# Reordering the selective scan of a fused two-layer block: late convolutions, more products on GpSimd, scores ahead of the last sum

## What was changed

- Two of the four convolutions, with their activations, are placed behind the first chunk; the second chunk is placed behind the broadcasts of the first four steps. The last two gate tiles and the table loads of ScalarE are arranged around this.
- In pass one GpSimd multiplies every second step by B and not every fourth. There are three buffers for that product and two for the copy it reads; the new ones lie in the tile of the context, which is now loaded after the last scan.
- ScalarE squares the first four pieces, summing the rows in the same instruction, and evacuates the first transposes of the feed-forward and of the pieces.
- The heads are placed two steps earlier against the scans. Pieces 4 to 7 and the second batch's norm are placed around the last scans, and the low halves of the last four Wq tiles (L1417) among the first heads. Wq is loaded in two halves.

```diff
+DB = 3
+UC = 2
 def by_pool(n):
-    return n % 4 == 3 and n < STEPS - 4
+    return n % 2 == 1 if n < ST else n % 4 == 3 and n < STEPS - 4
+def evac_by_act(name, k):
+    return k < {"f_xqT": 1, "f_hT": 2, "piece_T": 4}[name]
+def squares_by_act(p):
+    return p < 4
 def before_heads(pos):
-    return 6.1 + (pos - 66) * 0.36
+    return 6.1 + (pos - 64) * 0.36
 # TensorE's order
-    ("chunk", 1, -1.9)
+    ("chunk", 1, 0.6)
-    ("piece", 4, 60), ("piece", 5, 61.5), ("piece_T", 4, 63.6), ("piece_T", 5, 65.9), ("yT", 2, 65.6), ("yT", 3, 65.8)
+    ("piece", 4, 64.75), ("yT", 2, 65.6), ("yT", 3, 65.7), ("piece", 5, 66.0), ("piece_T", 4, 67.3), ("piece", 6, 67.2),
+    ("piece_T", 5, 68.6), ("piece", 7, 68.4)
 # GpSimd's order
-    *[("wq_lo", k, 63.95 + .05 * (k - 4)) for k in range(4, 8)]
+    ("f_stat", 1, 63.95), ("f_norm", 1, 64.9), ("piece", 4, 65.5), ("piece_pow", 4, 66.2), ("scores", 0, 66.7), ...
+    *[("wq_lo", k, 70.2 + 2.78 * (k - 4)) for k in range(4, 8)]
 # plan
-            yield before_heads(n - 1.15), "pool_dbu", n
+            yield before_heads(n - 1.65), "pool_dbu", n
 # TensorE
             conv(1, 0)
-            conv(0, 1)
 ...
             chunk(0)
+            conv(0, 1)
             conv(1, 1)
             B_proj(0)
 # ScalarE, start
+            u_out(0)
+            z_out(range(0, 3))
+            u_out(1)
+            z_out(range(3, 6))
             act.preload_act_table_set("natural_log_exp_and_others")
 ...
             soft_relu(0)
-            B_out(0)
+            act.preload_act_table_set("silu_and_others")
+            z_out(range(6, 8))
             for part in range(4):
                 soft_hi(part)
+            u_out(2)
+            u_out(3)
+            act.preload_act_table_set("natural_log_exp_and_others")
+            B_out(0)
             C_out(0)
 # ScalarE, piece
+                if squares_by_act(p):
+                    for a in range(GRP):
+                        last = act.activation(psq[p % 2][:, a * P:a * P + P], ps[:, 6, a * P:a * P + P], ACT.Square,
+                                              accum_out=rr[:, p % 4, a:a + 1])
 # VectorE, scan
-                dve.tensor_tensor_scan(hb[n % HB], dA[n % 3], dBu[n % 2], 0.0, ALU.mult, ALU.add)
+                dve.tensor_tensor_scan(hb[n % HB], dA[n % 3], dBu[n % DB], 0.0, ALU.mult, ALU.add)
 # GpSimd, product by B
-                pool.wait_ge(s["scan_done"], n - 1)
+                if n >= DB:
+                    pool.wait_ge(s["scan_done"], n - DB + 1)
-                pool.tensor_tensor(dBu[n % 2], ucopy, Bs[hf], ALU.mult)
+                pool.tensor_tensor(dBu[n % DB], ucopy[pool_steps(n) % UC], Bs[hf], ALU.mult)
```

More of the change, by code:

```diff
@@ L86 @@
 END = 16 * B + 10.2
+def evac_by_act(name, k):
+    return k < {"f_xqT": 1, "f_hT": 2, "piece_T": 4}[name]
+def squares_by_act(p):
+    return p < 4
 def before_heads(pos):
-    return 6.1 + (pos - 66) * 0.36
+    return 6.1 + (pos - 64) * 0.36
 FIRST_ORDER = {
-    "pe": [("B", 1, 9.6), ("C", 1, 9.7), ("chunk", 1, -1.9), ("chunk", 2, 10.6), ("chunk", 3, 21.2),
+    "pe": [("B", 1, 9.6), ("C", 1, 9.7), ("chunk", 1, 0.6), ("chunk", 2, 10.6), ("chunk", 3, 21.2),
            *[("G", g, 32.6 + .9 * g) for g in range(4)],
@@ L99 @@
            ("c_lnT", 0, 52.6), ("piece", 2, 53.7), ("c_lnT", 1, 55.6), ("piece", 3, 56.7), ("piece_T", 2, 57.5), ("piece_T", 3, 58.9),
-           ("piece", 4, 60), ("piece", 5, 61.5), ("piece_T", 4, 63.6), ("piece_T", 5, 65.9), ("yT", 2, 65.6), ("yT", 3, 65.8)],
+           ("piece", 4, 64.75), ("yT", 2, 65.6), ("yT", 3, 65.7), ("piece", 5, 66.0), ("piece_T", 4, 67.3), ("piece", 6, 67.2),
+           ("piece_T", 5, 68.6), ("piece", 7, 68.4)],
     "act": [("abs", 1, -0.6), ("expm", 1, 0.4), ("onep", 1, 1.4), ("ln", 1, 2.4), ("relu", 1, 2.6),
@@ L111 @@
             ("f_up", 0, 42.3), ("f_square", 0, 43.4), ("f_up", 1, 45.3), ("f_square", 1, 46.4),
-            ("c_lnT", 0, 53.1), ("piece", 2, 54.6), ("c_lnT", 1, 56.1), ("piece", 3, 57.6), ("piece", 4, 60.6), ("piece", 5, 62.1),
+            ("c_lnT", 0, 53.1), ("piece", 2, 54.6), ("c_lnT", 1, 56.1), ("piece", 3, 57.6), ("piece", 4, 65.2), ("piece", 5, 66.5), ("piece", 6, 67.6),
+            ("piece", 7, 68.9), ("f_xqT", 0, 40.8), ("f_hT", 0, 48.1), ("f_hT", 1, 51.2),
+            ("piece_T", 0, 47.1), ("piece_T", 1, 49.9), ("piece_T", 2, 58.1), ("piece_T", 3, 59.4),
             *[("wq_hi", k, 62.7 + .05 * (k - 4)) for k in range(4, 8)]],
@@ L122 @@
             ("c_stat", 1, 53.2), ("c_lnT", 0, 53.6), ("c_xn", 1, 54.5), ("piece", 2, 56.2), ("c_lnT", 1, 56.5), ("piece_T", 2, 58.1),
-            ("piece", 3, 58.6), ("piece_T", 3, 59.4), ("piece", 4, 61.7), ("piece", 5, 63.3), ("piece_T", 4, 65.5), ("piece_T", 5, 66.3),
-            ("y_out", 3, 65.3), ("y_gate", 3, 65.4), ("x1", 2, 66.2), ("x1", 3, 66.4)],
+            ("piece", 3, 58.6), ("piece_T", 3, 59.4), ("f_norm", 1, 64.6), ("f_quant", 1, 65.9), ("piece", 4, 65.95), ("piece", 5, 67.2),
+            ("piece_T", 4, 67.6), ("piece", 6, 68.5), ("piece_T", 5, 68.9), ("piece", 7, 69.6),
+            ("y_out", 3, 65.3), ("y_gate", 3, 65.4), ("x1", 2, 65.8), ("x1", 3, 65.85)],
     "pool": [*[("wk_lo", g, 29.6 + .8 * g) for g in range(4)], *[("wq_lo", k, 40.3 + 1.1 * k) for k in range(4)],
@@ L127 @@
              ("f_peak", 0, 44.6), ("f_peak", 1, 47.6), ("c_stat", 0, 50.5), ("c_stat", 1, 53.3), ("piece", 2, 55.5), ("piece_pow", 2, 56.7),
-             ("piece", 3, 58.2), ("piece_pow", 3, 59.3), ("piece", 4, 61.3), ("piece_pow", 4, 62.3), ("piece", 5, 62.8), ("piece_pow", 5, 64.3),
-             *[("wq_lo", k, 63.95 + .05 * (k - 4)) for k in range(4, 8)]],
+             ("piece", 3, 58.2), ("piece_pow", 3, 59.3), ("f_stat", 1, 63.95), ("f_norm", 1, 64.9), ("piece", 4, 65.5), ("piece_pow", 4, 66.2),
+             ("scores", 0, 66.7), ("piece", 5, 66.8), ("piece_pow", 5, 67.4), ("piece", 6, 68.2), ("piece_pow", 6, 68.8), ("piece", 7, 69.0), ("piece_pow", 7, 69.9),
+             *[("wq_lo", k, 70.2 + 2.78 * (k - 4)) for k in range(4, 8)]],
 }
@@ L271, in build @@
         wdt = work[:, 3584:4096].rearrange("p (k e) -> p k e", k=2)
-        dBu = [work[:, 4096 + HALF * i:4096 + HALF * (i + 1)] for i in range(2)]
+        late = ctxn[:, :, :].rearrange("p i c -> p (i c)")
+        dBu = [work[:, 4096 + HALF * i:4096 + HALF * (i + 1)] for i in range(2)] + [late[:, 0:HALF]]
         hb = [work[:, 5120 + HALF * i:5120 + HALF * (i + 1)] for i in range(HB)]
         hC = [work[:, 6656 + HALF * i:6656 + HALF * (i + 1)] for i in range(HC)]
-        ucopy = work[:, 8704:9216]
+        ucopy = [work[:, 8704:9216], late[:, HALF:2 * HALF]]
         def past_first(a):
@@ L298, in build @@
         w2q = w12q[:, 1, :].rearrange("p (k o) -> p k o", k=FT0)
-        Wqr = stage[:, 0:4096].rearrange("p (g k n) -> p g k n", g=4, k=2)
+        Wqr = [a.rearrange("p (g k n) -> p g k n", g=2, k=2) for a in (stage[:, 0:2048], cstage[:, 0:2048])]
         Wkr = cstage[:, 0:2048]
@@ L331, in build @@
         s = {}
-        for name in ("ld_ctxT ld_wc ld_x ld_sel ld_xp ld_small ld_w ld_ctxn ld_wq ld_wk ld_wo ld_wv ld_moe0 ld_moe1 ld_moe2 "
+        for name in ("ld_ctxT ld_wc ld_x ld_sel ld_xp ld_small ld_w ld_ctxn ld_wq ld_wq2 ld_wk ld_wo ld_wv ld_moe0 ld_moe1 ld_moe2 "
                      "ld_moe3 ld_esel ld_out dve_chain "
@@ L335, in build @@
                      "ld_dt wdt_mm wdt_evac bc_evac pre_done dabs drelu dexp done_1p dln dcorr ddelta dhi_done dlo_done "
-                     "wabs wsum_done iw_done wq_step wq_done nacol_done gate_done "
+                     "wabs wsum_done iw_done wq_step wq_done nacol_done gate_done gkq_done "
                      "dbc_done ubc_done exp_done dbu_done ucopied dbu_pool scan_done hc_done nsum_done yevac yg_done yT_done x1_done "
@@ L364, in _ @@
             sp.dma_start(wraw[1], d["w2"]).then_inc(s["ld_w"], 16)
-            sp.dma_start(ctxn[:, :, :], d["ctx"].rearrange("b (h p) c -> p (b h) c", p=P)).then_inc(s["ld_ctxn"], 16)
             sp.dma_start(gw[:, :, :], d["gw"]).then_inc(s["ld_ctxn"], 16)
@@ L374, in _ @@
             sp.wait_ge(s["wq_done"], 1 + QUANT // 3)
-            sp.dma_start(stage[:, 0:4096], d["Wq"]).then_inc(s["ld_wq"], 16)
+            sp.dma_start(stage[:, 0:2048], d["Wq"][:, 0:2048]).then_inc(s["ld_wq"], 16)
+            sp.wait_ge(s["wkl"], 4)
+            sp.dma_start(cstage[:, 0:2048], d["Wq"][:, 2048:4096]).then_inc(s["ld_wq2"], 16)
+            sp.wait_ge(s["scan_done"], STEPS)
+            sp.dma_start(ctxn[:, :, :], d["ctx"].rearrange("b (h p) c -> p (b h) c", p=P)).then_inc(s["ld_ctxn"], 16)
             sp.wait_ge(s["x2_done"], NT)
@@ L454, in _ @@
             pe.wait_ge(s["wabs"], 2)
-            pe.wait_ge(s["u_done"], 3)
-            pe.matmul(ps[:, 1, 0:2], ones[:, :], wsum[:, :], start=True, stop=True).then_inc(s["wsum_done"], 1)
+            pe.wait_ge(s["u_done"], 1)
+            pe.matmul(ps[:, 0, 0:2], ones[:, :], wsum[:, :], start=True, stop=True).then_inc(s["wsum_done"], 1)
             C_proj(0)
```

(96 more changed lines are left out.)

## The program it belongs to

```python
# layer 0: selective scan over ctx, gated by a norm of x
u = silu(causal_conv(in_proj(ctx)) + conv_b)
delta = softplus(dt_proj(dt_lo) + dt_b)            # dt_lo, B, C: projections of u
state = state * exp(delta * A) + (delta * u) * B   # one step per token, 16 states a channel
y = (sum_n state * C + D * u) * silu(z)            # z = layernorm(x)
x = x + tanh(g) * y
x = x + tanh(g) * ffn(layernorm(x))                # ternary weights, int8 rows, gelu twice
# layer 1: cross-attention of 16 heads to ctx with normed q and k, then 8 experts, top 2, and a shared one
x = x + tanh(g) * (softmax(rms(q) @ rms(k).T / sqrt(128)) @ v @ Wo)
x = x + tanh(g) * moe(layernorm(x))
```

## Where the time went without the edit

| | before |
|---|---|
| median of three runs | 709.61 us |
| the profiled execution | 711.6 us, span 709.8 us |
| TensorE busy | 614.4 us (87%) |
| VectorE busy | 510.5 us (72%) |
| GpSimd busy | 401.8 us (57%) |
| ScalarE busy | 355.0 us (50%) |
| scans (L1081) | 64, 1211 ns each, first at 42.3 us, last at 219.6 us |

### Profiler output for the unedited kernel

How to read it: one execution, slowest core, us unless ns; L and a number is a source line. 1 busy time by engine, 2 the same in 40 slices (tenths; PEclk the granted TensorE clock), 3 DMA queues, 4 the chain that set the end, 5 groups by cost and what they waited for, 6 DMA issues and landing times.

```text
span 709.8 us, 9386 instructions
## 1 busy us (share of the span) xinstructions
PE 614.4 (87%) x2894; PEld 456.9 (64%) x2900; DVE 510.5 (72%) x1059; ACT 355.0 (50%) x720; POOL 401.8 (57%) x384
## 2 busy tenths in 40 slices
PE   4678687866687688999999899999999989999996
PEld 3433344523344466877778678788888767877785
DVE  4478899889986768786898869976876475444322
ACT  2667876647132493448635485355445552333331
POOL 1036578677489566777768777677856222222222
PEclk9979999978898899999999999999999999999998
DMA  9600011000000000000000000200000100210001
GB/s 318 250 1 1 0 59 60 0 0 1 0 0 1 0 1 0 1 1 1 2 0 1 1 2 1 89 2 1 1 0 1 55 35 26 64 46 24 1 0 60
DMA packets 8064, 19.68 MB, mean 28 GB/s; under 512 B 1416, under 2 KB 4872, under 8 KB 7248
## 3 DMA queue, kind: packets, MB, share of 16 engines
q1 hardware_dynamic: 7936, 18.73, 7.5%
q0 software_dynamic: 80, 0.36, 0.2%
HBM read 18.04 MB, written 1.05 MB: 27 GB/s over the span
## 4 chain that ended last, share of the span: by engine, by line
PE 41%; DVE 17%; issue 6%; POOL 3%; ACT 3%; POOLq 0%; DVEq 0%; ACTq 0%
PE ps L391 15%; PE ps L726 6%; PE ps L609 5%; PE ps L634 5%; PE ps L645 4%; DVE hs L1243 3%; DVE rr L1215 2%; PE ps L621 2%; PE ps L597 2%; PE ps L712 1%; ACT work L909 1%; POOL work L1407 1%; DVE stage L1237 1%; DVE stage L1235 1%; DVE work L1259 1%
## 5 line engine op out<-in xcount | busy, mean ns | idle before, releaser
L909 ACT ACTIVATE work<-ps,hs,rq 128x256 f32<-128x256 f32 x128 | 71.1, 559 | 112.4 <-DVE hs L1248 110.2
L1407 POOL TENSOR_TENSOR work<-work,bcz 128x512 f32<-128x512 f32 x64 | 82.2, 1294 | 54.6 <-DVE work L1081 54.6
L1483 POOL TENSOR_TENSOR rK<-work,rK 128x512 fp32r<-128x512 f32 (+1 forms) x28 | 36.0, 1287 | 96.3 <-ACT rK L957 96.3
L464 PE MATMUL ps<-work,nwin 128*128 128x512 f32 x128 | 74.6, 671 | 12.5 <-DVE stage L1087 9.0
L1452 POOL TENSOR_TENSOR work<-work 128x512 f32<-128x512 f32 x64 | 66.6, 1041 | 25.1 <-ACT work L902 24.8
L1081 DVE TENSOR_TENSOR_SCAN work<-ps,work 128x512 f32<-128x512 f32 x64 | 76.9, 1211 | 4.8 <-ACT ps L809 4.7
L391 PE MATMUL ps<-rA 128*128 128x512 f32 (+1 forms) x304 | 78.9, 393 | 1.1 <-DVE x L1264 1.1
L1472 POOL TENSOR_TENSOR work<-work,hs 128x512 f32<-128x512 f32 x64 | 66.7, 1043 | 11.8 <-DVE hs L1253 11.8
L645 PE MATMUL ps<-G,work 128*128 128x256 f32 x256 | 67.6, 387 | 4.3 <-DVE work L1259 4.0
L1243 DVE TENSOR_REDUCE hs<-ps 128x2 f32<-128x512 f32 x64 | 43.9, 686 | 37.5 <-PE ps L609 37.1
L634 PE MATMUL ps<-work,ctxn 128*128 128x256 f32 x256 | 67.3, 386 | 0.0
(11 more groups left out here) (221 smaller groups left out, 1367.4 us busy)
## 6 DMA issues: line engine op xcount, KB each, us to landing
bcz<-in_moe SPq DMA_DIRECT2D x14, 384.0 KB, 3.0
stage<-in_w SPq DMA_DIRECT2D x2, 1024.0 KB, 8.9
G<-in_Wo SPq DMA_DIRECT2D x1, 2048.0 KB, 10.5
stage<-in_Wq SPq DMA_DIRECT2D x1, 2048.0 KB, 7.8
x<-in_x SPq DMA_DIRECT2D x1, 1024.0 KB, 7.5
cstage<-in_Wk SPq DMA_DIRECT2D x1, 1024.0 KB, 4.6
work<-in_WvT SPq DMA_DIRECT2D x1, 1024.0 KB, 6.7
out<-work SPq DMA_DIRECT2D x4, 256.0 KB, 2.2
```

The source lines that it names most:

```text
L464: pe.matmul(ps[:, Y_BANK, :], nwin[:, P - CH - CH * jj:2 * P - CH - CH * jj], hC[n % HC], start=(jj == 0), stop=(jj == JT - 1)).then_inc(s ...
L909: act.activation(Pb[n % 4][:, qt, :], ps[:, n % 2, qt * S:qt * S + S], ACT.Exp, bias=hs[:, n % 4, 2 + qt:3 + qt], scale=rq[:, (n // GRP) % ...
L1407: pool.tensor_tensor(hC[n % HC], hb[n % HB], Cs[hf], ALU.mult).then_inc(s["hc_done"], 1)
```

## Measured

The edit saved 1.4% of the run time.

The changed kernel takes 700.1 us (median of four runs, 697.74 to 701.28) against 709.82 us for the kernel before beside it: 9.7 us less, a ratio of 0.9857 (95% interval 0.9828 to 0.9887). The profiled execution took 700.18 us, with a span of 698.1 us. The profiled execution before, 711.6 us, lies 1.8 us above its median, so the two traces are further apart (11.7 us of span) than the medians.

The account below looks back on a forecast made before the run. Up to the heads the scans, 64 made in order by VectorE, were taken to bound the kernel, with early gains reaching the end. Start 5, pass one 3, pass two 5, behind the last scan 6: 19 us, so 690.5 us, between 680 and 702.

Parts of the forecast that it names:

- pass two: Second pass of scans: seven evacuations and four reductions move to ScalarE, four squares leave GpSimd; 5 us counted of some 7.5.
- The start: Up to the first scan: reordered convolutions, second chunk and broadcasts should bring the first scan about 5 us earlier.
- Pass one: First pass of scans: eight more products go from VectorE to GpSimd, 5.5 us off VectorE, of which 3 us counted.
- Behind the last scan: Chain after the scans: four GpSimd subtractions (5.38 us) go between the first heads, scores start earlier; 6 us counted.
- scores ahead of the last sum: Behind the last scan, scores start before the last sum; part of the 6 us counted there.
- The way to the slower side: GpSimd holds pass one's scans longer than VectorE gains, late squares and subtractions stall first heads: 714 us; slower given 0.06.

## Review

### Why the prediction was right in its direction, and twice too large

The forecast was 690.5 us, between 680 and 702, a sum of 19 us from four places; 9.7 us came, within the range and near its slow end. That it fell inside owes much to the width of the range. One term was about right, two were too large, and the stretch of the fourth became longer instead of shorter.

**The main cause of the gain: pass two, relieved by ScalarE.** The forecast counted 5 us for seven evacuations (copies out of PSUM) and four row sums taken off VectorE. With evacuations and squares put back alone the kernel took 705.77 us, some 5.5 us more than the changed kernel, and pass two, 101.12 us long before and 90.64 in the changed kernel, took 97.15 us. The size was right; the reason given, VectorE's busy time, is only part of it. With the squares and row sums alone back, pass two was already 94.85 us long. The rest of the mechanism is a wait: with a square on GpSimd behind a product by C, VectorE sat 2.69 us ahead of one row sum, and two neighbouring scans were 5.62 us apart; with the square on ScalarE 3.39. ScalarE had the room: before, it was busy 4.75 of the 20 us from 180 to 200 us. The Trainium skill, page "ScalarE: Activation LUTs", section "Rules for kernel authors", gives relu, max, min, add and mul to VectorE and not to ScalarE. A square is such a product, and no run here puts these squares on VectorE; VectorE was busy 19.74 of those 20 us.

**The start was put at 5 us and came out at about 1.3, if anything.** The step that failed was to carry the first scan's lead to the following ones. The first scan did come 7.1 us earlier, the second only 2.9, because ScalarE's order kept the second chunk's first operation ahead of the second exponential, while TensorE's order had moved that chunk behind the broadcasts of four steps: that operation waited 4.36 us for TensorE and the second scan 4.31 us for its exponential. With the old start back alone, the second scan came 0.8 us later and the kernel took 701.56 us, which is not clear of the changed kernel (near 700.2 us beside the same kernel before). And 4.8 of the 7.1 us were still there with the old start: the second step's product, which had waited 3.42 us ahead of the first scan in VectorE's order, is made by GpSimd in the changed kernel, and the first convolution alone came 1.2 us earlier in that run. Whether moving ScalarE's entries too would have kept the lead was not tried.

**Pass one was put at 3 us and the products came out at about 1.4, if anything.** The step that failed was that VectorE's freed time counts. With the products back alone VectorE was busy 4.1 us longer, but the stretch from the second scan to pass two went only from 72.81 to 73.27 us, and the kernel took 701.66 us, which is not clear of the changed kernel. VectorE's idle time grew from 5.8 to 9.4 us instead. About half of that is in a stretch in which TensorE was busy nearly throughout: in 16 us with the projections for pass two, TensorE was busy 15.72 us and VectorE 9.38, and with the products back 15.22 and 11.50, at a granted clock of 0.90 and 1.00. ScalarE's copy of a projection waited 4.61 us for TensorE there, and a scan 2.30 us for the exponential behind that copy. The Trainium skill, page "Perfetto Trace Analysis", section "Identifying the Most-Contended Engine", says to find the engine with the highest occupancy and to optimize that first. The traces of pass one agree that VectorE is that engine (67.52 of 73.27 us with the products back), but the return there was 0.5 us for 4.1 us taken off it.

**Behind the last scan 6 us were counted; that stretch became 2.8 us longer.** Two opposite parts were taken for one gain. Moving the four subtractions away did help: with them back on the path the kernel took 703.8 us, 3.6 us more, where the block itself had taken 5.38 us before. The new places of the heads, of pieces 4 to 7 and of the second batch's norm cost more than that: with the old places, and the subtractions still late, the kernel took 696.41 us, 3.8 us less than the changed kernel. Two pieces moved behind the last scan save 1.9 us of scans, but squares, powers and products of four pieces then go through GpSimd one after another, between row sums and evacuations in VectorE's order. The second batch's rows were quantized by 216.8 us, and their transposition began only at 224.30:

```profile
219.83 0.91 PE L616 MATMUL ps<-ident,work 128*128 128x128 f32 x4 [4.18 <-POOL work L1544]
...
221.81 0.69 DVE L1287 TENSOR_REDUCE rr<-work 128x4 f32<-128x512 f32 x1 [4.17 <-POOL work L1529]
...
224.30 0.58 PE L533 MATMUL ps<-identb,u 128*128 128x128 bf16 x4 [3.56 <-DVE stage L1307]
```

TensorE first waited 4.18 us to transpose piece 4 (L616), then 3.56 us for the evacuation of that piece from the PSUM bank that the rows' transposition (L533) writes too. The evacuation stood in VectorE's order behind the row sum of piece 5, which waited 4.17 us for GpSimd's square. The first up-projection started at 231.95 us. The step that failed was that scores ahead of the last sum bring time: the first softmax came 27 us earlier, at 209.19 us, but the end goes through the second batch and the pieces.

**The way to the slower side** was that GpSimd holds pass one and late work stalls the first heads, at 714 us. The first is not seen: none of VectorE's waits that the profile names in pass one of the changed kernel is for GpSimd; they end with ScalarE or TensorE. The second is real but small: the new places cost 3.8 us.

The parts undone one by one (evacuations and squares, subtractions, products, start, places) give 5.5 + 3.6 + 1.4 + 1.3 - 3.8 = 8.0 us of the 9.7, of which the 1.4 and the 1.3 are not clear of nothing. The rest was not tried alone: the third product buffer, the later load of the context, Wq in two halves; and the parts need not add up.

### What to carry to other kernels

When every engine works through its list in order, look at every engine that shares a chain before moving an operation on one of them. Here the second chunk was moved on TensorE and not on ScalarE, and its entry there held the exponential that was meant to go ahead by more than 4 us; moving both is the next thing to try. A small operation that goes from one busy engine to another and back, like a square on GpSimd between two VectorE steps, can cost its wait and not its length (2.69 us here); moving the whole of it to an engine with room was the best part of this change. Time taken off the busiest engine counts only where that engine is what the others wait for: 4.1 us taken off VectorE in pass one gave 0.5, and in part of that pass TensorE was busy nearly throughout while VectorE waited. Cut both profiles at the same events, not at the same times, to see which stage gave and which took.

### What the runs showed of the hardware that was not expected

A change of ScalarE's function tables at the start cost the load alone: in the timeline of the changed kernel the work before it ended at 24.58 us, the load at 24.60 us took 1.28 us, and the next activation began at 25.89.

Squaring with a row sum on ScalarE is two instructions for each 128 columns, here 0.27 to 0.29 us and a read of the sum of 0.20 to 0.22 us that overlap: four of them, 512 columns, took from 195.42 to 196.57 us, 1.15 us in all. With the squares back on GpSimd, one square of 128x512 took 1.05 us there, and its row sum on VectorE 0.69 us more.
